# The causal mask of the third query tile: from two TensorE products to VectorE's pass over the scores

### Which function is being tuned?

```python
h = _L0_tok_ref(x, ...)                                  # 32 x 376 x 256
q, k, v = heads(_layernorm(h) @ wq + bq), heads(... wk), heads(... wv)
scores = jnp.einsum('bhqd,bhkd->bhqk', q, k) / jnp.sqrt(16.)
scores = jnp.where(causal, scores, -jnp.inf)
weights = jax.nn.softmax(scores, axis=-1)
h = h + einsum('bhqk,bhkd->bhqd', weights, v) @ wo + bo
h = h + _L0_ffn_ref(_layernorm(h), ...)
```

### Which lines change?

For the units of the third query tile, TensorE no longer adds the two mask products; the bank is handed over after the scores. VectorE replaces the reduction by one instruction that adds a mask row `later` (376 columns of float32 in SBUF, built once at the start), writes the sum back to the bank, and puts out the negated maximum. The wait ahead of it becomes a wait of its own with a semaphore increment behind it. The first and second tiles stay as they were.

```diff
+        later = sb("later", [P, NT * P])
...
+                eng.affine_select(out=later[:, :], in_=later[:, :], compare_op=ALU.is_ge, fill=MASKED,
+                                  base=P * (NT - 1), pattern=[[-1, NT * P]], channel_multiplier=1)\
+                    .then_inc(later_set, 1)
...
+        MASK_ON_READ = (2,)
...
-                    eng.matmul(ps[0:T[t], m * w:(m + 1) * w], q[rows, slot, t * P:t * P + T[t]],
-                               k[rows, slot, 0:w], start=(m == 0), stop=False, skip_group_check=True)
+                    whole = t in MASK_ON_READ
+                    last = eng.matmul(ps[0:T[t], m * w:(m + 1) * w], q[rows, slot, t * P:t * P + T[t]],
+                                      k[rows, slot, 0:w], start=(m == 0), stop=whole and m == len(heads) - 1,
+                                      skip_group_check=True)
+                    if whole and m == len(heads) - 1:
+                        last.then_inc(max_scores, 1)
...
-                    if st.maxima:
+                    if st.maxima and MAX_UNITS[u][0] not in MASK_ON_READ:
                         hide_later_keys(g, u)
...
-                    eng.wait_ge(max_scores, st.at(1, GROUPS * UNITS, n + 1))
                     t, heads = MAX_UNITS[u]
+                    if t in MASK_ON_READ:
+                        wait_alone(eng, max_scores, st.at(1, GROUPS * UNITS, n + 1), passed_dve)
+                    else:
+                        eng.wait_ge(max_scores, st.at(1, GROUPS * UNITS, n + 1))
...
-                    eng.tensor_reduce(dst, src, AX.X, ALU.max, negate=True).then_inc(max_taken, 1)
+                    if t in MASK_ON_READ:
+                        at = P * (NT - 1 - t)
+                        for m in range(len(heads)):
+                            last = eng.tensor_tensor_reduce(out=src[:, m, :], in0=src[:, m, :],
+                                                            in1=later[0:T[t], at:at + w], scale=-1.0, scalar=-MASKED,
+                                                            op0=ALU.add, op1=ALU.min, accum_out=dst[:, m:m + 1])
+                        last.then_inc(max_taken, 1)
+                    else:
+                        eng.tensor_reduce(dst, src, AX.X, ALU.max, negate=True).then_inc(max_taken, 1)
```

More of the change, by code:

```diff
@@ L235, in attention_phase @@
             bias_ps = sem("bias_ps")
+            later_set = sem("later_set")
             MIX_LOADS, QKV_LOADS, LATE_LOADS = 16 * 6, 16 * 5, 16 * 3
@@ L269, in _ @@
                 eng.memset(own_row[:, :, :], 0.0).then_inc(zeroed, 1)
-                eng.wait_ge(zeroed, 3)
+                eng.memset(later[:, :], 0.0).then_inc(zeroed, 1)
+                eng.wait_ge(zeroed, 4)
                 eng.affine_select(out=ident[:, :], in_=ident[:, :], compare_op=ALU.not_equal, fill=1.0,
@@ L770, in _ @@
             def _(eng):
+                eng.wait_ge(later_set, 1)
                 HALF_1_AT, HALF_0_AT = (10, 11, 12, 13, 16), (22, 24, 25, 26, 27)
```

### What did one profiled run look like?

How to read it: one execution, slowest core, us unless ns; L and a number is a source line. 1 busy time by engine, 2 the same in 40 slices (tenths; PEclk the granted TensorE clock), 3 DMA queues, 4 the chain that set the end, 5 groups by cost and what they waited for, 6 DMA issues and landing times. The chain is left out here.

```text
span 2054.7 us, 49086 instructions
## 1 busy us (share of the span) xinstructions
PE 1844.1 (90%) x14417; PEld 1369.1 (67%) x14418; DVE 1395.2 (68%) x3805; ACT 977.6 (48%) x2062; POOL 957.2 (47%) x1315
## 2 busy tenths in 40 slices
PE   3799999999999999999999999948999997899893
PEld 3677777767777777777777776525666564788882
DVE  3358777777877877877877778536676665255554
ACT  1145655655655655665665655523333331444441
POOL 4023444444444444444434434424666665077776
PEclk7579999999999999999999999758999999899997
DMA  2233333333433433433333333343323232599996
GB/s 63 62 103 121 134 118 125 136 117 121 139 115 123 139 112 124 136 114 124 130 120 123 128 120 114 107 109 102 119 99 118 99 103 78 195 324 350 348 338 213
DMA packets 214514, 291.08 MB, mean 142 GB/s; under 512 B 44854, under 2 KB 176666, under 8 KB 214426
## 3 DMA queue, kind: packets, MB, share of 16 engines
q1 hardware_dynamic: 168634, 183.07, 28.5%
q10 hardware_dynamic: 27744, 57.68, 7.5%
q0 software_dynamic: 18048, 49.31, 7.1%
HBM read 83.25 MB, written 129.69 MB: 104 GB/s over the span
## 5 line engine op out<-in xcount | busy, mean ns | idle before, releaser
L797 DVE TENSOR_REDUCE neg_max<-bank 120x1 f32<-120x376 f32 (+2 forms) x896 | 527.2, 598 | 257.8 <-PE bank L589 247.7
L722 ACT ACTIVATE probs<-bank 128x376 f32<-128x376 f32 (+2 forms) x896 | 454.3, 522 | 304.3 <-PE bank L607 298.0
L575 PE MATMUL bank<-k_rows,q_rows 64*128 64x128 f32 (+2 forms) x1536 | 429.2, 352 | 50.7 <-DVE neg_max L797 26.4
L607 PE MATMUL bank<-q_rows,k_rows 64*120 64x120 f32 (+2 forms) x1536 | 394.5, 341 | 2.8 <-ACT probs L722 2.6
L575 PEld LDWEIGHTS bank<-k_rows,q_rows 64*128 64x128 f32 (+1 forms) x1536 | 239.3, 188 | 207.0 <-DVE neg_max L797 67.3
L908 POOL TENSOR_SCALAR_AFFINE_SELECT probs<-probs 128x512 f32<-128x512 f32 (+1 forms) x384 | 233.3, 627 | 283.6 <-ACT probs L722 283.5
L589 PE MATMUL bank<-causal,own_row 64*120 64x120 bf16 (+4 forms) x1792 | 278.3, 236 | 0.0
L1709 POOL DMA_INDIRECT x_sorted<-r_normed,route x188 | 183.3, 975 | 113.8 <-DVE route L1562 61.5
L2060 POOL DMA_INDIRECT y_got<-y_sorted,p_route x188 | 182.1, 969 | 112.8 <-DMA p_route<-route_dram 56.5
L607 PEld LDWEIGHTS bank<-q_rows,k_rows 64*128 64x128 f32 (+1 forms) x1536 | 224.7, 186 | 8.9 <-ACT probs L722 5.4
L589 PEld LDWEIGHTS bank<-causal,own_row 64*128 64x128 bf16 (+2 forms) x1792 | 179.6, 117 | 28.5
(11 more groups left out here) (204 smaller groups left out, 3790.4 us busy)
## 6 DMA issues: line engine op xcount, KB each, us to landing
x_sorted<-zeros ACTq DMA_DIRECT2D x32, 816.0 KB, 3.9
y_sorted<-zeros ACTq DMA_DIRECT2D x32, 816.0 KB, 4.4
x_rows<-x_sorted SPq DMA_DIRECT2D x51, 512.0 KB, 6.4
y_sorted<-p_y_rows SPq DMA_DIRECT2D x51, 512.0 KB
q_rows<-q_flat_hi SPq DMA_DIRECT2D x256, 94.0 KB
k_rows<-k_flat_hi SPq DMA_DIRECT2D x256, 94.0 KB
q_rows<-q_flat_lo SPq DMA_DIRECT2D x128, 94.0 KB
k_rows<-k_flat_lo SPq DMA_DIRECT2D x128, 94.0 KB
```

What stands on the lines that cost most here:

```text
L575: eng.matmul(ps[0:T[t], m * w:(m + 1) * w], q[rows, slot, t * P:t * P + T[t]], k[rows, slot, 0:w], start=(m == 0), stop=False, skip_group_ ...
L607: last = eng.matmul(ps[0:T[t], m * w:(m + 1) * w], k[64 * c:64 * c + 64, slot, t * P:t * P + T[t]], q[64 * c:64 * c + 64, slot, t * P:S], ...
L722: eng.activation(probs[g % 2][0:T[t], first:first + len(heads), OFF[t]:OFF[t] + w], bank_exp[n % 2][0:T[t], 0:len(heads) * w].rearrange("k ...
L797: eng.tensor_reduce(dst, src, AX.X, ALU.max, negate=True).then_inc(max_taken, 1)
```

### How fast was the old version?

| | before |
|---|---|
| median of 3 runs | 2071.51 us (2063.82 to 2071.94) |
| the profiled execution | 2056.45 us, its span 2054.7 us |
| TensorE matmul, busy | 1844.1 us (90%) |
| TensorE weight load, busy | 1369.1 us (67%) |
| VectorE, busy | 1395.2 us (68%) |
| ScalarE, busy | 977.6 us (48%) |
| GpSimd, busy | 957.2 us (47%) |
| maxima (L797), 896 reductions | 527.2 us, 598 ns each |
| mask products (L589), 1792 matmuls | 278.3 us busy, overlapping others |

### What was expected?

The prediction took TensorE to bound the attention stage: 51 us of masks removed, roughly half (some 25 us) returned by new waits, net about 25 us less. It gave 2047 us, range 2005 to 2092.

### What happened to the run time?

About level: a run takes 0.48% more time than it did.

| | before | after |
|---|---|---|
| median | 2062.88 us (37 runs) | 2073.57 us (37 runs) |
| ratio | | 1.0048 (95%: 1.0035 to 1.006) |
| profiled span | 2054.7 us | 2064.9 us |
| one attention step | 38.79 us | 39.04 us |
| TensorE matmul, busy | 1844.1 us | 1799.5 us |

The kernel became slower by about 10 us, half a per cent, where about 25 us less was forecast. "One attention step" (28 units; one step for each batch) is taken from the trace: the distance between the first score products of steps 5 and 29, divided by 24.

A forecast was written before the change was run, and what follows sets the result against it.

The forecast's parts named there:

- 0.10 us for the masks: Third-tile attention units: 0.44 us a unit less about 0.34 us for two score products; 51 us over 512 units.
- All of it on the engine that sets the pace: Attention stage: the 51 us of mask products all come off TensorE, taken as the limit, busy 388 of 400 us.
- 0.1 to 0.2 us more a unit: Third-tile units: fused pass with write-out and extra semaphore step adds this to VectorE, 51 to 102 us in all.
- New waits that return half of the gain, some 25 us: Runs of four third-tile units, two banks: VectorE is slower there, so new waits return roughly half the gain.
- The way to the other side: Fused pass about 0.9 us, VectorE fills up, TensorE waits over 0.15 us a unit; about 2095 us; chance of slower 0.23.

### Why was the prediction wrong?

The prediction was 2047 us, about 25 us less than the 2071.51 us known then, in a range from 2005 to 2092 us. The time lies inside that range, but it moved the other way: from 2062.88 to 2073.57 us over 37 runs each (ratio 1.0048, 1.0035 to 1.006).

**The main cause.** TensorE fills two banks of scores in turn and VectorE takes the maxima from them. The gain went into waits at this hand-over, and the change made the hand-over longer. A step of the attention pipeline, one batch's worth, has 28 units, each of which fills one of these banks; 16 of them are of the third query tile. Without the masks and with nothing in their place, a step took 38.29 us in place of 38.79; with VectorE's wait made separate as well, 38.61 us; with the fused instruction on top, which is the changed kernel, 39.04 us. That is -0.50, +0.32 and +0.43: 0.25 us a step, 8 us over 32 steps, of the 10 us measured (7 to 12 by the interval). That the place and not the number of fused units decides is shown by splitting them: fused in the 5 units a step that have slack behind them (TensorE has other work there for longer than the hand-over takes), a step took 38.57 us; fused in the other 11, 39.30 us and 2083.79 us in all.

**"0.10 us for the masks", 51 us in all: mis-sized.** The prediction took the price from one unit's length (0.44 us) less two products of 0.17 us each. Where no wait hides it, taking two mask products away moved the next unit up by 0.07 to 0.08 us (from unit 25 to 26 2.72 us in place of 2.79, from unit 3 to 4 0.27 in place of 0.35), 1.2 us a step and 38 us in all.

**"All of it on the engine that sets the pace": wrong, and the step that failed.** TensorE was busy 388 of 400 us, yet a step is a chain that passes between the engines. At four places in it (units 1, 6, 13 and 21) TensorE starts 0.1 us after VectorE has given back a bank of the third tile. Time saved on TensorE ahead of such a place is in part only waited away there: with the masks out and nothing in their place, 0.7 of the 1.2 us were lost, and by the steps 16 us were left of 38.

**"0.1 to 0.2 us more a unit", as VectorE time: wrong kind of cost.** VectorE is occupied 0.48 us by the fused pass and was 0.47 us by the reduction, and its read-out of 142 ns overlaps the next instruction; its busy time in 400 us went from 314.9 to 318.9 us only. What grew is latency, 0.07 us at each end: with VectorE idle, it starts 0.62 us after TensorE's product in place of 0.55, although the masks are gone, and TensorE has the bank 0.71 us after VectorE's start in place of 0.64. Most of the first is the separate wait (0.47 us without masks, 0.58 with that wait; the last 0.04 us came with the fused instruction). The prediction named it as an extra step and gave it no latency.

**New waits that return half of the gain, some 25 us: right in kind, wrong in size.** TensorE's matmuls wait 25.1 us for banks of maxima in 400 us, against 7.1 before. The distances that end in such a wait grew by 1.3 us a step and all others shrank by 1.05 us: the waits returned more than the whole gain.

**The way to the other side.** It was given as a fused pass of 0.9 us that fills VectorE. The pass took 0.55 us and VectorE was never full; TensorE waited all the same.

**What stays open.** Some 2 us of the 10, though the 8 us of the steps lie within the interval of the measured loss. The profiled run of the changed kernel was 4.2 us late by its third step; one VectorE instruction of its set-up took 12.6 us, against 1.3 before. With the mask row filled but not used the times showed nothing (1.0004 of before, 0.9978 to 1.003), and with it filled last the changed kernel took 1.0012 of before (0.9988 to 1.0037), less than its steps alone would make it; neither is fine enough to say what the set-up costs on average. Nor did any run part the fused instruction from its read-out, which together cost the 0.43 us.

### What carries over to other kernels?

Where two engines hand banks to each other, a high busy share does not make an engine's every microsecond worth saving: follow for one period who releases each start, and count a saving only up to the next release by the other engine. Moving work across such a hand-over costs latency at both ends (a wait of its own ahead, a second instruction that signals behind), even if the receiving engine has room. If it is done at all, do it in the units with slack behind them: with the mask moved in 5 such units a step became 0.22 us shorter, with it moved in the 11 others 0.51 us longer. Even then the kernel's time did not fall (ratio 1.0004, 0.9978 to 1.003).

### What was not expected of the hardware?

The fused add-and-minimum over 376 float32 columns of a bank, with its write back to the bank, held VectorE hardly longer than a plain reduction: 0.48 us from start to next start against 0.47. Its result came later through the read-out of 142 ns.

A wait that stands alone, with its semaphore increment, cost 0.11 us of latency when VectorE was idle (0.47 to 0.58 us), and 0.11 us behind short instructions (2.24 to 2.35 us from unit 3 to unit 4); behind a long one, such as the reciprocals ahead of unit 13, it cost nothing (VectorE took unit 13 up 1.52 us after its products in both).

A set-up instruction on 128x128 elements took between 1.2 and 12.6 us in eight profiles while GpSimd was filling memory, and each time it ended within 0.1 us of the end of a fill. It differed in kernels whose set-up was the same as well (1.31, 3.87 and 1.18 us).
